# A graph network's first layer as one stage: norms by pieces, label tiles by TensorE, rows block by block

## The chip, the cores and the metric

The kernel runs on one core of a Trainium2 chip. The time is that of the device in microseconds, first to last instruction of the program; the median of three runs of the kernel before is 1589.75 us (1589.04 to 1591.48).

## The reference, cut to what matters

Four graph layers follow one another, each with a layer norm and a residual. Only the first and the start of the second are touched:

```python
h = jnp.maximum(_layernorm(x, axis=-1), 0.0)          # x: 5000 x 128
adj1 = adj * (y @ y.T)                                 # y: one-hot labels, 16 classes; adj: 5000 x 5000 of 0 and 1
adj1 = adj1 / jnp.maximum(jnp.sum(jnp.abs(adj1), axis=1, keepdims=True), 1e-12)
x = x + 0.9 * (adj1 @ h) + 0.1 * h0
h = jnp.maximum(_layernorm(x, axis=-1), 0.0)          # second layer
x = x + _mamba(norm(relu(adj @ h @ gcn_w + gcn_b)), ...)
```

## The kernel before, in words

Rows are padded to 5120: 40 tiles of 128 (T), or 10 blocks of 512 output rows (NB, W). A block's piece of the adjacency is 128 partitions x 40 tiles x 512 columns; it is worked in 10 chunks (NCH) of 4 tiles, 1 MB of fp32 each, in a ring of 5 buffers.

There is no scheduler: each engine has its own program, written by hand, and runs it in order; semaphores join them. Stages are blocks that end in a barrier of all engines. `setup` loads x and the labels, makes the identity and looks for a label entry that is neither 0 nor 1. `aggregate_masked` does layer 1; `mixer` does layer 2.

`aggregate_masked` first builds labels as numbers, by column (`label_col`) and by row (`label_row`, L247), then the norm (`layernorm`) over all 40 tiles: statistics (L135, L139), root (L158, L160, L113 to L116), Relu by ScalarE into `agg` (L164), and two fp16 halves of it into `hh` (L150, L152). Only then does the loop over blocks run. In it, for a chunk k:

- SyncE loads chunk k into `adj` when its ring slot has been read by both readers (L232).
- ScalarE counts nonzero entries (Sign, L258, with an accumulator read), and issues the store of the compact fp8 bits to DRAM (L261).
- VectorE turns the chunk to fp8 bits (L303), masks chunk k-1 (L293: `same` and `bits`), and compares labels for chunk k, one instruction for each of 4 tiles (L311).
- TensorE gathers: 16 matmuls of 257 columns (L351): high half, low half, and a column of ones that gives the row sum.

At a block's end everything drains: the last mask, the last gather, ScalarE copies the low sums (L265), VectorE adds them to the high ones and makes the inverse (L319 to L326), GpSimd scales and adds h0 and x (L368 to L378). The next block's first conversion stands behind that on VectorE; its loads were issued as slots came free.

`mixer` starts with the norm of all 40 tiles again (same helper), and its TensorE reads `hh` group by group.

## Time and profile before

| what | value |
|---|---|
| median of three runs | 1589.75 us |
| the profiled execution's own time | 1590.58 us |
| its span | 1586.5 us |
| mean granted TensorE clock | 0.906 |
| VectorE busy | 1192.9 us (75%) |
| TensorE busy | 1135.4 us (72%) |
| ScalarE busy | 775.1 us (49%) |
| HBM read, written | 269.29 MB, 29.49 MB |

Of the span, 0 to 55 us are setup, labels and the first norm; 55 to 465.4 the ten blocks of layer 1; 465.4 to 490 the last rows, a barrier and the second norm; then come the mixer, the third layer and the fourth. Averages over the span mix these stages, so the stage is read by windows and by the timeline.

### The profile page before, as it was taken

Reading aid. Unit: us, or ns where it says so; the run is one execution under the profiler, and the core shown is the slowest. Engines: PE = TensorE matmul, PEld = TensorE weight load, DVE = VectorE, ACT = ScalarE, POOL = GpSimd, SP = SyncE. Lnnn points to the kernel's source line nnn. Section 1 sums busy time; section 2 is a strip of 40 time slices with the busy share of each in tenths; the row PEclk is TensorE's granted clock in tenths of the full one; section 3 lists DMA queues with packets and bytes.
Section 4 is the critical chain, followed back from the end, with each engine's and each line's share of the span. In section 5 each row is a group of like instructions: output and inputs, shape, how many; then the busy total and the mean of one; then the engine's idle time right before and its main releaser. Section 6 shows DMA issues by size and latency. Waiting matters only on the chain. (4 is left out here: it accounts for less than half of the span.)

```text
span 1586.5 us, 21138 instructions
## 1 busy us (share of the span) xinstructions
PE 1135.4 (72%) x5556; PEld 646.3 (41%) x5556; DVE 1192.9 (75%) x1956; ACT 775.1 (49%) x1205; POOL 692.6 (44%) x530
## 2 busy tenths in 40 slices
PE   1355555554446889999899989999887732099995
PEld 0244333433332333444344434444333332088885
DVE  4889999999984278898889888888999846713332
ACT  4745455555544546565555646464664243213333
POOL 0011221121121387787878777877889523300000
PEclk9978888888887999999999999999998956599998
DMA  6588888888843365655556555656455200055551
GB/s 215 204 316 321 315 328 318 321 319 321 319 179 107 116 202 168 195 179 184 178 173 179 181 176 170 203 163 211 136 169 164 88 1 1 6 183 162 162 166 50
DMA packets 109340, 299.46 MB, mean 189 GB/s; under 512 B 13176, under 2 KB 13824, under 8 KB 96320
## 3 DMA queue, kind: packets, MB, share of 16 engines
q1 hardware_dynamic: 93440, 269.99, 51.3%
q10 hardware_dynamic: 15840, 28.84, 4.7%
q8 instruction: 17, 0.28, 0.1%
q14 instruction: 43, 0.35, 0.1%
HBM read 269.29 MB, written 29.49 MB: 188 GB/s over the span
## 5 line engine op out<-in xcount | busy, mean ns | idle before, releaser
L759 POOL TENSOR_TENSOR bx_fast<-dtu_fast,bbc_fast 128x512 f32<-128x512 f32 x320 | 417.7, 1334 | 1.9 <-POOL dtu_fast L744 1.0
L949 DVE TENSOR_TENSOR_SCAN hs_fast<-ps,state_fast,bx_fast 128x512 f32<-128x512 f32 x320 | 399.5, 1269 | 10.6 <-issue 6.3
L351 PE MATMUL ps<-h_halves,masked 128*128 128x257 f16 x1600 | 219.5, 298 | 217.1 <-DVE masked L293 217.1
L1123 PE MATMUL ps<-agg,ident 128*128 128x512 f32 x640 | 332.7, 609 | 3.8 <-DVE yg_fast L965 3.8
L910 ACT ACTIVATE ps<-dts_fast,decay_fast 128x512 f32<-128x512 f32 x320 | 217.4, 688 | 222.4 <-DVE hs_fast L949 220.9
L351 PEld LDWEIGHTS ps<-h_halves,masked 128*128 128x128 fp8e4 x1600 | 163.4, 106 | 273.5 <-issue 240.8
L258 ACT ACTIVATE sign_out<-adj 128x2048 bf16<-128x2048 uint32 x100 | 191.0, 1910 | 143.9 <-DVE bits L303 143.2
L471 PE MATMUL ps<-h_halves,bits_l 128*128 128x257 f16 x1600 | 179.0, 275 | 67.1 <-DMA bits_l<-adj_compact 67.1
L1053 PE MATMUL ps<-bits_fast,h_halves 128*128 128x512 fp8e4 x800 | 208.6, 385 | 25.0 <-DVE h_halves L152 24.6
L471 PEld LDWEIGHTS ps<-h_halves,bits_l 128*128 128x128 fp8e4 x1600 | 157.0, 98 | 89.0 <-issue 67.3
L311 DVE TENSOR_SCALAR same_label<-label_now,label_col 128x512 fp8e4<-128x512 bf16 x400 | 190.1, 535 | 0.0
L957 DVE TENSOR_TENSOR agg<-hs_fast,ps 128x512 f32<-128x512 f32 x240 | 159.1, 663 | 33.2 <-PE ps L1112 32.6
L1123 PEld LDWEIGHTS ps<-agg,ident 128*128 128x128 f32 x640 | 123.3, 195 | 89.6 <-issue 53.7
L751 POOL TENSOR_TENSOR agg<-hs_fast,cbc_fast 128x512 f32<-128x512 f32 x80 | 101.8, 1273 | 131.4 <-DVE hs_fast L949 87.9
L1053 PEld LDWEIGHTS ps<-bits_fast,h_halves 128*128 128x128 f16 x800 | 78.1, 99 | 169.9 <-issue 110.1
L368 POOL TENSOR_SCALAR h_block<-h_block 128x512 f32<-128x512 f32 x10 | 25.7, 2574 | 248.5 <-DMA h_block<-in_L_gnn_h 248.5
L303 DVE TENSOR_SCALAR bits<-adj 128x2048 fp8e4<-128x2048 f32 x100 | 129.6, 1296 | 4.3 <-issue 3.9
L1112 PE MATMUL ps<-c_parts_fast,pick_fast 96*128 96x512 bf16 x240 | 94.3, 393 | 53.4 <-DVE agg L957 50.0
L1112 PEld LDWEIGHTS ps<-c_parts_fast,pick_fast 96*128 96x128 bf16 x240 | 23.7, 99 | 142.8 <-DVE agg L957 96.6
L498 DVE TENSOR_TENSOR tail_s_blk<-ps,low_l 128x256 f32<-128x256 f32 x20 | 8.2, 420 | 97.9 <-ACT low_l L486 97.9
L1069 PE MATMUL ps<-h_transposed_fast,w_tap_fast 128*128 128x512 f32 x160 | 77.8, 611 | 2.4 <-ACT h_transposed_fast L829 2.2
L371 POOL TENSOR_TENSOR agg<-agg,l_r 128x512 f32 x10 | 10.4, 1040 | 138.9 <-DVE l_r L326 138.9
(269 smaller groups left out, 1172.3 us busy)
## 6 DMA issues: line engine op xcount, KB each, us to landing
adj<-in_adj SPq DMA_DIRECT2D x100, 1024.0 KB, 7.0
bbc_fast<-bc_rows SPq DMA_DIRECT2D x320, 256.0 KB, 3.6
adj_compact<-bits ACTq DMA_DIRECT2D x100, 256.0 KB, 6.2
bits_fast<-adj_compact SPq DMA_DIRECT2D x80, 320.0 KB, 3.9
bits_l<-adj_compact SPq DMA_DIRECT2D x40, 640.0 KB, 4.0
cbc_fast<-bc_rows SPq DMA_DIRECT2D x80, 256.0 KB, 3.3
x_cur<-in_x SPq DMA_DIRECT2D x1, 2560.0 KB, 10.6
h_block<-in_L_gnn_h SPq DMA_DIRECT2D x10, 256.0 KB, 7.1
```

The lines of the kernel that those rows point to most:

```text
L258: act.activation(junk[:, k % 2, :], adj[:, k % RING, :].bitcast(U32), ACT.Sign, accum_out=m.nz[:, bass.ds(ib * NCH + k, 1)]).then_inc(coun ...
L303: dve.tensor_scalar(bits[:, r, :], adj[:, r, :], 1.0, None, ALU.is_equal, saturate=False).then_inc(bits_ready, 1)
L311: eq = dve.tensor_scalar(same[:, k % 2, j * W:(j + 1) * W], label_now[:, :], label_col[:, k * CH + j, 0:1], None, ALU.is_equal, saturate=F ...
L351: mm = pe.matmul(m.acc[it // 2][:, it % 2, 0:HW], masked[:, k % MR, at:at + P], m.hh[:, k * CH + j, 0:HW], start=(k + j == 0), stop=(k == ...
L471: mm = pe.matmul(m.acc[2 * par + it // 2][:, it % 2, 0:HW], bits[:, k, j * W + it * P:j * W + (it + 1) * P], m.hh[:, k * QT + j, 0:HW], st ...
L759: pool.tensor_tensor(bx[:, u % RG, :], dtu[:, q, u // ST, :], bbc[:, u % 4, :], ALU.mult).then_inc(bx_ready, 1)
L910: act.activation(da_bank[u % 3], dts[:, q, u // ST, :], ACT.Exp, scale=decay[:, u:u + 1]).then_inc(a_ready, 1)
L949: dve.tensor_tensor_scan(hs[:, u % RG, :], da_bank[u % 3], bx[:, u % RG, :], state[:, u:u + 1], ALU.mult, ALU.add).then_inc(scan_done, 1)
L957: dve.tensor_tensor(ps[:, u % RG, :], hs[:, u % RG, :], c_bank[at % 2], ALU.mult).then_inc(p_ready, 1)
L1053: mm = pe.matmul(agg_bank, m.hh[:, t, half * D:(half + 1) * D], bits[:, k % 4, (t % SL) * W:(t % SL + 1) * W], start=(i == 0), stop=(i == ...
L1112: pe.matmul(c_bank[at % 2], pick[:, n * P:(n + 1) * P], c_parts[:, q, :], start=True, stop=True).then_inc(c_ready, 1)
L1123: pe.matmul(y_bank, m.ident[:, :], ps[:, u % RG, :], start=(n == 0), stop=(n == ST - 1)).then_inc(p_used, 1)
```

## The change

`setup` and `aggregate_masked` become one function, `first_layer`, without a barrier between them, and the norm of layer 2 leaves `mixer`.

- x comes in 5 pieces of 8 tiles, ahead of the first adjacency chunks on SyncE's queue; the labels on ScalarE's. Statistics, root, Relu and halves are done per piece; in block 0 they stand between its chunks. The Newton steps of the root go to GpSimd, 7 small instructions a piece.
- Of a block's 40 label comparisons 12 (the last tile of a chunk, the last two in chunks 8 and 9) become a matmul of the one-hot labels with 512 columns (TensorE, into one of two banks) and a copy to fp8 `same` (ScalarE). The number row `label_row` goes; a block's row comes from a matmul (L486) and a copy (L295).
- The loop is shifted: block 0 is written out, then 9 passes. A block's last mask and gather stand in the next block's first chunk, and its sums are copied (`evict`), finished by VectorE (`finish_*`), normed and stored as fp16 halves in `agg` during chunks 1 to 8 of the next block. After block 9 all of that stands alone.
- `mixer` has no norm, reads `agg`, and takes its scratch from `hh`. The ones column of `hh`, which the later layers' gathers read, is written again by GpSimd in the third layer.
- The check for odd label entries reads labels laid out by node over 128 partitions.

```diff
-            with act.Fori(0, NB) as ib:
...
-                act.activation(label_now[:, :], label_row[:, bass.ds(ib * W, W)], ACT.Copy).then_inc(now_ready, 1)
...
+                    if k == 0:
+                        act.wait_ge(row_full, ib + 1)
+                        act.wait_ge(compared, ib * NCH + 1)
+                        act.activation(label_now[:, :], m.acc[3][:, 1, :], ACT.Copy).then_inc(now_ready, 1)
...
+                    act.wait_ge(chunk_masked, ib * NCH + (k + 1))
+                    for n, j in enumerate(TILES_AT[k]):
+                        at = tiles_before(k) + n
+                        act.wait_ge(label_full, ib * TILES + (at + 1))
+                        act.nop(nofuse=True)
+                        act.activation(same[:, k % 2, j * W:(j + 1) * W], m.acc[2][:, at % 2, :], ACT.Copy, saturate=False).then_inc(tile_ready, 1)
...
+                    if before is not None:
+                        if k == 1:
+                            evict(before)
+                        if k == 4:
+                            root_next(before)
+                        if k == 6:
+                            rectify_next(before)
...
+            def finish_sums(b):
+                dve.wait_ge(evicted, b * 2 + 2)
+                dve.wait_ge(h0_in, b * 16 + 16)
+                dve.wait_ge(x_stored, b + 1)
+                dve.scalar_tensor_tensor(out=x_now[:, :, :], in0=h0[:, :, :], scalar=0.1, in1=m.x[:, tile_rows(b), :], op0=ALU.mult, op1=ALU.add).then_inc(finish_step, 1)
+                dve.tensor_scalar(inv[:, :], sums[:, :, 2 * D], L1_FLOOR, HS / 0.9, ALU.max, ALU.mult).then_inc(finish_step, 1)
+                dve.tensor_tensor(total[:, :, :], sums[:, :, 0:D], sums[:, :, D:2 * D], ALU.add).then_inc(finish_step, 1)
...
+                    for j in range(CH - len(TILES_AT[k])):
+                        eq = dve.tensor_scalar(same[:, k % 2, j * W:(j + 1) * W], label_now[:, :],
+                                               label_col[:, k * CH + j, 0:1], None, ALU.is_equal, saturate=False)
...
+            def body(ib, before):
+                for k in range(NCH):
+                    labels(ib, k)
+                    if k:
+                        gather(ib, k - 1)
+                    elif before is not None:
+                        gather(before, NCH - 1)
...
-                    if first(ib) and half == 0 and t % GT == 0:
-                        pe.wait_ge(halves_ready, t // GT + 1)
...
-                    mm = pe.matmul(agg_bank, m.hh[:, t, half * D:(half + 1) * D], bits[:, k % 4, (t % SL) * W:(t % SL + 1) * W],
+                    mm = pe.matmul(agg_bank, m.agg[:, t, half * D // 2:(half + 1) * D // 2].bitcast(FP16), bits[:, k % 4, (t % SL) * W:(t % SL + 1) * W],
```

ScalarE, one chunk inside the loop of the kernel before (chunk 3 of a block: Sign, then the issue of the store):

```order
L258 ISA [waits counted,adj_in3]
L258 ACTIVATE sign_out,count_nonzero<-adj 128x2048
L260 REGISTER_ALU
L261 ISA [waits bits_ready]
L261 DMA adj_compact<-bits 128x1024
```

And chunk 1 with what follows it in the changed kernel (`sums` is the copy of the previous block's accumulators):

```order
L299 ACTIVATE sign_out,count_nonzero<-adj 128x2048
L302 REGISTER_ALU
L305 REGISTER_ALU [waits chunk_masked]
L307 ACTIVATE same_label<-ps 128x512 [waits label_full]
L308 REGISTER_ALU
L311 ISA [waits bits_ready]
L311 DMA adj_compact<-bits 128x1024
L276 ISA
L279 ACTIVATE sums<-ps 128x514 [waits x_done,masked_used]
L279 ACTIVATE sums<-ps 128x514
```

A tile copy stands between Sign and the store's issue, and it waits for a mask and for a matmul; the copy of the sums left the block's end for the next block's chunk 1.

VectorE at the end of a block before (mask of chunk 9, then the sums from PSUM, with nothing of the next block between):

```order
L293 TENSOR_TENSOR masked<-same_label,bits 128x512 [waits masked_used,bits_ready,compared]
L316 ISA [waits masked_used]
L319 ISA [waits low_ready,x_step]
L319 TENSOR_TENSOR agg<-ps,low_part 128x256
L321 TENSOR_SCALAR l_r<-ps 128x2
```

And in chunk 2 of the next block in the changed kernel:

```order
L424 TENSOR_SCALAR bits<-adj 128x2048 [waits adj_in2,bits_out2]
L382 ISA
L383 ISA [waits evicted]
L385 ISA [waits x_stored,h0_in]
L385 SCALAR_TENSOR_TENSOR x_now<-h_block,x_cur 128x512
L386 TENSOR_SCALAR l_r<-sums 128x4
L387 TENSOR_TENSOR total<-sums 128x512
L371 REGISTER_ALU
L372 REGISTER_ALU [waits bits_ready]
L373 REGISTER_ALU [waits compared]
L376 TENSOR_TENSOR masked<-same_label,bits 128x512 [waits tile_ready,masked_used]
```

The sums are finished from SBUF, one block later, ahead of a mask that TensorE waits for.

TensorE in the changed loop (chunks 0 and 1: label row, label tile, and the gather of the chunk before):

```order
L486 MATMUL ps<-yt,code 128x512
L489 ISA
L491 MATMUL ps<-yt 128x512 [waits tile_ready]
L494 ISA
L503 MATMUL ps<-h_halves,masked 128x257 [waits chunk_masked]
L503 MATMUL ps<-h_halves,masked 128x257 x15
L489 REGISTER_ALU
L491 MATMUL ps<-yt 128x512 [waits tile_ready]
L494 ISA
L496 REGISTER_ALU [waits chunk_masked]
L503 MATMUL ps<-h_halves,masked 128x257 [waits evicted]
```

Before, this loop held gathers alone. Now the label matmul of a chunk stands behind the gather of two chunks earlier.

## Rows read from the trace of the kernel before

**Rows 1.** The page's 40 slices: busy tenths of VectorE and of the DMA engines.
```profile
DVE  4889999999984278898889888888999846713332
...
DMA  6588888888843365655556555656455200055551
```

**Rows 2.** Windows: stretch, us, busy PE PEld DVE ACT POOL, clock, DMA share, GB/s.
```profile
93.90:465.40 371.50, 195.49 (x1440) 145.92 (x1440) 342.34 (x594) 188.85 (x205) 64.06 (x36) 0.85 0.82 310
101.00:134.00 33.00, 21.60 (x159) 16.34 (x160) 31.15 (x55) 16.02 (x16) 1.78 (x1) 0.88 0.96 368
465.40:490.00 24.60, 0.01 (x1) 0.01 (x1) 14.90 (x94) 7.66 (x19) 11.61 (x11) 0.60 0.34 100
```

**Rows 3.** Timeline: start, us, engine line op xcount [idle <-releaser], before the loop.
```profile
6.06 5.48 DVE L106 SCALAR_TENSOR_TENSOR y_junk<-yt_chk 16x5120 bf16<-16x5120 f32 x1 [4.97 <-DMA yt_chk<-in_L_gnn_y]
...
16.95 4.47 ACT L244 ACTIVATE yt<-yt 16x5120 bf16<-16x5120 f32 x1 [3.40 <-DMA yt<-in_L_gnn_y]
...
23.33 7.82 DVE L135 BATCH_NORM_STATS2 stats_l<-x_cur 128x6 f32<-128x128 f32 x40
...
31.19 2.74 DVE L139 BATCH_NORM_AGGREGATE mv_l<-stats_l 128x2 f32<-128x6 f32 x40
...
37.16 15.49 ACT L164 ACTIVATE agg<-x_cur,shift_l,rstd_l 128x128 f32<-128x128 f32 x40 [1.19 <-DVE shift_l L144]
...
41.10 1.23 DVE L152 TENSOR_TENSOR h_halves<-agg,h_halves 128x1024 f16<-128x1024 f32 x1
```

**Rows 4.** Timeline of one chunk late in block 1.
```profile
126.47 1.66 DVE L311 TENSOR_SCALAR same_label<-label_now,label_col 128x512 fp8e4<-128x512 bf16 x4
126.64 1.91 ACT L258 ACTIVATE sign_out<-adj 128x2048 bf16<-128x2048 uint32 x1 [1.31 <-DVE bits L303]
...
126.69 1.92 PE L351 MATMUL ps<-h_halves,masked 128*128 128x257 f16 x16 [1.40 <-DVE masked L293]
128.06 1.21 DVE L303 TENSOR_SCALAR bits<-adj 128x2048 fp8e4<-128x2048 f32 x1
...
129.19 0.68 DVE L293 TENSOR_TENSOR masked<-same_label,bits 128x512 uint32<-128x512 uint32 x1
129.43 0.36 ACTq L261 DMA_DIRECT2D adj_compact<-bits  x1
```

**Rows 5.** Timeline from block 1 to block 2.
```profile
134.89 0.63 ACT L253 ACTIVATE label_now<-label_row 128x512 bf16 x1
...
135.41 1.91 ACT L258 ACTIVATE sign_out<-adj 128x2048 bf16<-128x2048 uint32 x1
...
138.55 3.69 DVE L311 TENSOR_SCALAR same_label<-label_now,label_col 128x512 fp8e4<-128x512 bf16 x4
...
142.16 1.22 DVE L303 TENSOR_SCALAR bits<-adj 128x2048 fp8e4<-128x2048 f32 x1
```

**Rows 6.** Timeline: ScalarE in the second chunk of block 0.
```profile
59.09 0.37 ACTq L261 DMA_DIRECT2D adj_compact<-bits  x1
...
59.65 1.91 ACT L258 ACTIVATE sign_out<-adj 128x2048 bf16<-128x2048 uint32 x1 [0.66 <-ACT sign_out L258]
```

**Rows 7.** Windows, as rows 2: the gather after an idle stretch.
```profile
102.80:106.10 3.30, 3.30 (x16) 2.32 (x17) 3.30 (x7) 1.98 (x3) 0.00 (x0) 0.50 0.95 314
```

**Rows 8.** Timeline: last rows of layer 1, start of the mixer.
```profile
470.01 1.26 POOL L378 TENSOR_TENSOR x_cur<-x_cur,agg  x1 [0.15 <-POOL x_cur L375]
...
471.90 0.10 POOL L725 MEMSET eps_fast<- 128x1 f32 x1
...
472.21 1.76 SPq L675 DMA_DIRECT2D bits_fast<-adj_compact  x4
...
490.02 19.54 PE L1053 MATMUL ps<-bits_fast,h_halves 128*128 128x512 fp8e4 x80 [24.61 <-DVE h_halves L152]
...
509.69 0.60 ACT L801 ACTIVATE agg<-ps 128x512 f32<-128x512 f32 x1 [8.97 <-PE ps L1053]
```

**Rows 9.** The page's DMA issues: median us to landing.
```profile
bits_fast<-adj_compact SPq DMA_DIRECT2D x80, 320.0 KB, 3.9
```

More of the change, by code:

```diff
@@ new lines, in root_group, with root_next, rectify @@
+            def root_group(g):
+                at = slice(g * GT, (g + 1) * GT)
+                root(g, lnv[:, at], y0[:, at], mv[:, at, 1])
+            def root_next(b):
+                root(b + T // GT, lnv_now[:, :], y0_now[:, :], mv_now[:, :, 1])
+            def rectify(g):
+                act.wait_ge(shift_ready, g + 1)
+                if g >= 2:
+                    act.wait_ge(halves_ready, g - 1)
+                for t in range(GT):
+                    of = slice(g * GT + t, g * GT + t + 1)
+                    last = act.activation(h[:, g % 2, t, :], m.x[:, g * GT + t, :], ACT.Relu, scale=rstd[:, of], bias=shift[:, of])
+                last.then_inc(h_ready, 1)
+                act.wait_ge(h_ready, g + 1)
+                act.activation(m.hh[:, g * GT:(g + 1) * GT, 0:D], h[:, g % 2, :, :], ACT.Copy).then_inc(high_ready, 1)
@@ new lines, in rectify_next @@
+            def rectify_next(b):
+                act.wait_ge(shift_ready, b + (T // GT + 1))
+                act.wait_ge(halves_ready, b + T // GT)
+                act.activation(m.x[:, tile_rows(b), :], x_now[:, :, :], ACT.Copy).then_inc(x_stored, 1)
+                for it in range(BT):
+                    last = act.activation(h[:, 0, it, :], x_now[:, it, :], ACT.Relu, scale=rstd_now[:, it:it + 1],
+                                          bias=shift_now[:, it:it + 1])
+                last.then_inc(h_ready, 1)
+                act.wait_ge(h_ready, b + (T // GT + 1))
+                act.activation(high(b), h[:, 0, 0:BT, :], ACT.Copy).then_inc(high_ready, 1)
@@ L267, in _ @@
+            blocks(act, body)
+            evict(NB - 1)
+            root_next(NB - 1)
+            rectify_next(NB - 1)
         @block.vector
@@ new lines, in finish_inverse, with finish_rows @@
+            def finish_inverse(b):
+                dve.wait_ge(finish_step, b * STEPS + 2)
+                dve.reciprocal(inv[:, :], inv[:, :]).then_inc(finish_step, 1)
+            def finish_rows(b):
+                dve.wait_ge(finish_step, b * STEPS + 4)
+                for it in range(BT):
+                    last = dve.scalar_tensor_tensor(out=x_now[:, it, :], in0=total[:, it, :], scalar=inv[:, it:it + 1],
+                                                    in1=x_now[:, it, :], op0=ALU.mult, op1=ALU.add)
+                last.then_inc(x_done, 1)
@@ L307, in _ @@
                         dve.nop(nofuse=True)
-                    else:
-                        mask(ib, k - 1)
-                    for j in range(CH):
+                    for j in range(CH - len(TILES_AT[k])):
                         eq = dve.tensor_scalar(same[:, k % 2, j * W:(j + 1) * W], label_now[:, :],
@@ L313, in _ @@
                     eq.then_inc(compared, 1)
[L314 to L326 removed]
+                    if before is not None and k == 2:
+                        finish_rows(before)
+            for g in range(3):
+                group_stats(g)
+            label_columns()
+            blocks(dve, body)
+            mask(NB - 1, NCH - 1)
+            finish_sums(NB - 1)
+            finish_inverse(NB - 1)
+            finish_rows(NB - 1)
+            finish_stats(NB - 1)
+            finish_moments(NB - 1)
+            finish_low(NB - 1)
+            dve.wait_ge(halves_ready, T // GT + NB)
         @block.tensor
@@ new lines, in scale_and_shift @@
+                assert count[0] == NORM_STEPS
+                pool.sem_inc(shift_ready, 1)
+            for g in range(T // GT):
+                at = slice(g * GT, (g + 1) * GT)
+                scale_and_shift(g, mv[:, at, :], var[:, at], neg_mean[:, at], y0[:, at], tmp[:, at], rstd[:, at], shift[:, at])
+            with pool.Fori(0, NB) as b:
+                scale_and_shift(b + T // GT, mv_now, var_now[:, :], neg_mean_now[:, :], y0_now[:, :], tmp_now[:, :], rstd_now[:, :],
+                                shift_now[:, :])
```

356 lines of the change are left out of this document (207 added, 149 removed).

## The prediction

> **What bounds the kernel now.** The 40 slices come first: VectorE stands at 8 and 9 tenths from the second slice to the eleventh, and so do the DMA engines [rows 1]. That is layer 1. The windows tell more. Nine blocks take 371.5 us, 41.3 each; in them VectorE is busy for 342.3 of the 371.5, ScalarE for 188.9, and the DMA engines have a share of 0.82 [rows 2]. In the good part of a block (101 to 134 us) the DMA share is 0.96 at 368 GB/s [rows 2]. So two resources are nearly full inside a block, and both have a hole at its end.
>
> The timeline of a chunk shows who paces it [rows 4]: four compares start 1.59 us ahead of the conversion (0.40 each), that starts 1.13 ahead of the mask, and the mask takes 0.68, of which some 0.08 overlap the next compare: 1.59 + 1.13 + 0.60 = 3.32 us, with no gap. Ten of these are 33.2, so 8.1 us of a block's 41.3 are its end. Two things are in there. The gather must finish before ScalarE can go on, after which the first Sign runs at 135.41 [rows 5]. And the first four compares of the new block take 3.69 us instead of 1.66 [rows 4, 5], beside the GpSimd operations that scale and add the rows.
>
> Around the loop: the first Sign of block 1 starts at 93.9, the last gather ends at 465.4, and the mixer's first matmul starts at 490.0, with TensorE idle for all the 24.6 between [rows 2, 8]. These three marks carry the sum.
>
> **Block 0.** Before, it had to wait for the whole norm. Now its pieces stand between chunks on ScalarE, which paces this block. The labels, asked for first, were there at 6.06 [rows 3]; now they share the engines with x, I take 8 (6 to 12). The cast takes 4.47, two roots some 1, the GpSimd steps 1 more: the first Relu at 14.6. A piece is 8 Relus at 15.49/40 = 0.387, 3.1 us, and a copy of 1024 columns, 1.0 (two of the 0.60 of 512 less overlap [rows 8]), 4.2 in all. Two pieces and the third root: 23.5; the label copy 0.6, and chunk 0 with its tile 2.7: 26.8. Chunks 1 to 3 take 4.2 + 2.7 and twice a root, 21.7: 48.5. Chunks 4 to 7 go at 2.93 (VectorE, below), 8 and 9 at 3.3, and the last fp16 half (1.23 [rows 3]) and the label check cost VectorE about 1: 68. VectorE's statistics of a piece are (7.82 + 2.74)/5 = 2.1 us [rows 3] and lie beside this; DMA has to bring x and about 15 chunks by then, some 22 MB, which at 370 GB/s is 60 us, also beside it. So block 1 starts at 68 instead of 93.9 (64 to 75).
>
> **A block in the loop,** three budgets.
> VectorE: eight chunks with three compares are 3.32 - 0.40 = 2.92, two with two are 2.52: 28.4. Added: x with h0 and the total, 0.68 each by the mask, which has two inputs of 512 words too [rows 4], the inverse and its reciprocal 0.35, four row updates at about 0.2, statistics (7.82 + 2.74)/10 = 1.06, the low half 0.62: 4.2. With the loop's turn and a dozen handovers, 33.5.
> DMA: unchanged bytes, 10.49 MB of adjacency, 2.62 of bits, 0.26 of h0: 13.37 MB. At 368/0.96 = 383 GB/s full, 34.9.
> ScalarE: Sign takes 1.91 [rows 4], with its accumulator read about 2.0 (188.9 us over 90 chunks is 2.10, the block ends' copies included [rows 2]). The whole cycle Sign, issue, Sign was 2.66 once [rows 6], of which 0.37 is the DMA's issue on its sequencer and 0.2 what follows it. Now a tile copy stands between: 12 of them at 0.6 are 7.2. Label row 0.6, sums 2 x 0.6, root 0.6, and the norm's part (x back 0.6, four Relus 1.55, the high half 0.6, handovers) 2.9: 5.3. If the issue is hidden behind the tile copy, which is in the datapath then, the block is 20.1 + 7.2 + 5.3 + about 0.5 = 33.1; if none is, 10 x 2.66 + 7.2 + 5.3 = 39.1. The trace shows the sequencer running ahead: the label copy is busy from 134.89 to 135.52, and the Sign behind it, which has waits of its own, starts at 135.41 [rows 5]. I take it as mostly hidden. The Trainium skill says the like (Perfetto Trace Analysis, Sequencer Loop: an engine instruction is pushed into a queue for the engine, a control instruction the sequencer starts itself); by that rule the first figure holds, and no row here has an issue beside a busy ScalarE to show it.
>
> So nothing is under 35, and three budgets within 2 us of each other get in each other's way. Walking the loop I find three places. Chunk 3: VectorE does the sums ahead of mask 1, the gather follows, and the label matmul behind it, so ScalarE waits 1 to 2 us for tiles 3 and 4; VectorE doesn't. Chunk 6: ScalarE is away for 2.9 us and VectorE waits about 0.9 for the tile. Chunks 8 and 9: two tiles each make ScalarE 3.3 against VectorE's 2.5, 0.7 each. That is about 2.3 on VectorE's 33.5, and a little for loads that arrive late at a DMA share of 0.95: 36.8 a block, against 41.3. Nine: 331.
>
> TensorE has 16 matmuls in 1.92 and a label matmul of about 0.4 a chunk [rows 4, 8], well inside. After an idle stretch the clock granted is 0.50, that is 1.2 GHz, and 16 take 3.30 [rows 7]; the drains that brought it there go.
>
> **From the last block to the mixer.** The last mask and gather come after ScalarE's last tile: 3 us. Then the chain that has no cover: sums 1.3, x, inverse and total 1.5, reciprocal 0.3, rows 0.9, statistics and moments 1.3, root 0.6, five GpSimd steps, x back and Relu 2.1, high 0.7, low 0.7. A small GpSimd instruction isn't in the trace; the nearest is a memset of one column, 0.10 [rows 8], from above the 1.26 of one with 512 columns [rows 8]; with the wait between them I take 0.3 each, 1.5. Sum 10.9, 11 with the end. Barrier 0.9 (471.27 to 472.21 [rows 8]), and the mixer's first bits land 3.9 us after their issue [rows 9], with 0.4 for that: 5.1. The norm that stood here (its statistics, Relus and first half kept TensorE until 490.0) is gone. The mixer's other loads and GpSimd's mask table lay beside the norm; their first reader comes 19.7 us after the first matmul [rows 8], so they would have to take more than 19 us from the barrier to be seen.
>
> **Sum.** 68 + 331 + 3 + 11 + 5 = 418 for the mixer's first matmul, instead of 490.0: 72 us less. The memset in the third layer is under 0.5 us. The profiled execution took 1590.6, 0.8 over the median of the runs; so 1519 by it, 1518 to 1519 by the median. Of the 72, block 0 gives 26, the nine blocks 40, the transition 6.
>
> One rule speaks against it. Compares take twice as long beside GpSimd work [rows 5], and here GpSimd gets seven steps a block in the middle of VectorE's stream, five of them between the root in chunk 4 and the Relus in chunk 6, where ScalarE would stand still. If each step waited out one conversion (1.21) they would take 6.5 us; two chunks later is 7.3, so it just fits, and costs nothing in the loop; with ScalarE late by 1 us a block it would be 9 us more. The Trainium skill gives the reason (SBUF — State Buffer, two separate sides: VectorE and GpSimd share a port pair as an exclusive lock, and the loser waits for the whole instruction); by that rule the sum is the 1528 that these rows give.
>
> **The rivals.**
> *ScalarE becomes the bound* (its issues aren't hidden, or its waits for label tiles add up): 39.1 to 41.3 a block, 9 x 2.3 to 4.5 = 21 to 41 us more: 1540 to 1560. For it: no row shows an issue beside a busy ScalarE, and it gets the most new work. Against: the overlap in rows 5.
> *DMA alone is the bound*, with the waits inside its shadow: 34.9 a block, 17 less: 1502.
> *The mixer doesn't start earlier*, since something else than the norm holds it (its constants, the mask table): up to 14 us more, 1532. The row of its first matmul names the half from VectorE as what released it, so I hold it small.
> *Slower: the label tiles put the engines in lockstep.* TensorE's queue has the label matmul of chunk k+1 behind the gather of k-1, which waits for a mask, which waits for ScalarE's tile. Mask 0.7, gather 3.3 at the low clock [rows 7], label 0.4, tile 0.6 and four handovers of 0.15: 5.6 us. It is walked once in two chunks, as both tile banks and `same` buffers are double, so 2.8 a chunk and inside the 3.7. If it is walked once a chunk, a block is 56 us, and the time 1519 + 9 x 19 = 1690. Slower than before it is from 44.8 us a block on (72/9 + 36.8), 4.5 a chunk. Against it: the tile copy waits for the mask of two chunks before, by the order's waits.
>
> **How the numbers follow.** Forecast (35.5 to 38.5 a block) 0.50; ScalarE the bound 0.24; DMA alone 0.12; lock or a held mixer 0.07; no gain that can be measured 0.02; lockstep or the like 0.05. A measurement of this kernel tells 0.2%, 3 us, from no change. The forecast's own range is 1507 to 1534; two in ten may be left out, so it goes to the DMA floor below and most of the ScalarE case above: 1498 to 1557. Faster 0.93, same 0.02, slower 0.05.
>
> **What would show it.** The mixer's first matmul near 418; the first Sign of block 1 near 68; blocks of 36 to 38 us with a DMA share over 0.92; no compare of 3.69; Sign starts 2.7 us apart or so where the tile copy is in between, with the store's issue inside the copy. ScalarE the bound: it is busy or issuing all the time, and VectorE waits for tile copies in most chunks. The forecast is wrong if a block is over 39 or the clock granted in the loop is near 0.5.

## The result, and the profile after

| | before | after |
|---|---|---|
| median of the runs, us | 1589.51 (1589.04 to 1591.48, 4 runs) | 1494.35 (1490.90 to 1495.13, 4 runs) |
| ratio, 95% interval | 1 | 0.9395 [0.9378, 0.9412] |
| the profiled execution and its span, us | 1590.6, 1586.5 | 1490.9, 1489.3 |
| block 1 starts | 93.9 | 66.7 |
| one block of the loop | 41.3 | 34.6 |
| last gather of the layer ends | 465.4 | 380.7 |
| mixer's first matmul | 490.0 | 396.3 |

In five more rounds on another chip the changed kernel had 1494.11 us and a ratio of 0.9402 [0.9389, 0.9415]. The forecast was 1519 with a range from 1498: the kernel is faster than that. Of the 95 us, 94 are there when the mixer's first matmul starts: block 0 gives 27 of them (26 was forecast), the nine blocks 60 (40), the transition 7 (6). Behind that mark the work is the same.

The page's slices answer to [rows 1]. One is 37 us now, and layer 1 fills ten instead of twelve.

```profile
DVE  6899999999206798988898889888999556522223
...
DMA  8899999998326565655565656564555000255551
```

The windows answer to [rows 2] (stretch, us, busy PE PEld DVE ACT POOL with their instructions, granted clock, DMA share, GB/s): one block, nine blocks, block 0, and the stretch between the last gather and the mixer.

```profile
101.30:136.00 34.70, 25.84 (x173) 17.14 (x173) 33.10 (x66) 30.23 (x45) 7.73 (x7) 0.90 1.00 390
66.70:378.00 311.30, 224.46 (x1554) 150.49 (x1551) 295.52 (x584) 272.22 (x387) 53.41 (x63) 0.93 0.97 375
0.00:66.70 66.70, 31.48 (x203) 19.01 (x204) 48.72 (x144) 54.64 (x91) 12.58 (x43) 0.87 0.83 306
380.70:396.30 15.60, 0.03 (x1) 0.01 (x1) 4.54 (x17) 5.67 (x11) 4.77 (x13) 0.57 0.13 40
```

VectorE is busy for 33.1 of the 34.7 us of a block and ScalarE for 30.2. Before it was 342.3 of 371.5 over nine blocks for VectorE and 188.9 for ScalarE [rows 2]: VectorE has lost 5 us of work a block, ScalarE has got 9, and the hole at the block's end is gone. Where VectorE's other 1.7 us are, the waits say (engine, line waited for, releaser: us in total over nine blocks, times, longest).

```profile
ACT same_label L307 <- PE ps L491: 24.2, 25, 2.5
...
DVE masked L376 <- PE ps L503: 5.6, 17, 0.4
ACT label_now L295 <- PE ps L486: 5.3, 9, 1.5
DVE x_now L385 <- ACT sums L279: 4.3, 9, 0.5
ACT x_cur L267 <- POOLq L534: 3.9, 8, 0.5
DVE same_label L452 <- ACT label_now L295: 2.1, 9, 0.7
DVE masked L376 <- ACT same_label L307: 2.1, 9, 0.2
```

In these nine blocks none of VectorE's waits is for a load. ScalarE waits more than VectorE does, and that costs little: it has 30.2 us of work in 34.7.

The timeline around the next norm's GpSimd steps and the Relus (start, us, engine line op, out<-in, count, [idle before <-releaser]) is used twice below.

```profile
118.11 0.21 ACT L244 ACTIVATE y_now<-lnv_now 128x4 f32<-128x4 f32 x1
...
118.46 1.98 POOL L79 TENSOR_TENSOR tmp_now<-y_now 128x4 f32<-128x4 f32 x1 [0.56 <-ACT y_now L244]
118.56 1.22 DVE L424 TENSOR_SCALAR bits<-adj 128x2048 fp8e4<-128x2048 f32 x1
...
119.70 0.69 DVE L376 TENSOR_TENSOR masked<-same_label,bits 128x512 uint32<-128x512 uint32 x1
...
120.30 1.27 DVE L452 TENSOR_SCALAR same_label<-label_now,label_col 128x512 fp8e4<-128x512 bf16 x3
...
121.38 1.99 POOL L82 TENSOR_TENSOR rstd_now<-tmp_now,y_now 128x4 f32<-128x4 f32 x1
...
123.51 0.25 POOL L543 TENSOR_TENSOR shift_now<-neg_mean_now,rstd_now 128x4 f32<-128x4 f32 x1
123.96 0.63 ACT L267 ACTIVATE x_cur<-x_now 128x512 f32 x1 [0.49 <-POOLq L534]
```

One slow stretch is left in every block. TensorE waits for the copy of the sums ahead of the gather of chunk 0 (nine times in nine blocks, 3.55 to 4.1 us each). In the block shown here the gather then runs at a granted clock of 0.50, 1.2 GHz, and takes 3.60 us instead of 1.92; in each of blocks 1 to 8 one or two gathers take 2.5 to 3.6. ScalarE waits for the label tile that is queued behind it (PE is TensorE, ACT is ScalarE).

```profile
107.31:110.91 3.60, 3.60 (x17) 2.29 (x17) 3.42 (x10) 1.74 (x2) 0.00 (x0) 0.50 1.03 429
...
107.31 3.60 PE L503 MATMUL ps<-h_halves,masked 128*128 128x257 f16 x16 [3.55 <-ACT sums L279]
...
111.54 0.60 ACT L307 ACTIVATE same_label<-ps 128x512 fp8e4<-128x512 f32 x1 [2.49 <-PE ps L491]
```

At the block's turn there is no drain left; the rows answer to [rows 5]. The first compares take 1.27 for three, 0.42 each, as in the middle of a block, where it was 3.69 for four.

```profile
135.31 0.69 DVE L376 TENSOR_TENSOR masked<-same_label,bits 128x512 uint32<-128x512 uint32 x1 [0.43 <-PE ps L503]
135.47 0.60 ACT L295 ACTIVATE label_now<-ps 128x512 bf16<-128x512 f32 x1 [0.48 <-PE ps L486]
135.96 1.90 ACT L299 ACTIVATE sign_out<-adj 128x2048 bf16<-128x2048 uint32 x1
136.14 0.34 ACTq L311 DMA_DIRECT2D adj_compact<-bits  x1
...
136.17 1.28 DVE L452 TENSOR_SCALAR same_label<-label_now,label_col 128x512 fp8e4<-128x512 bf16 x3 [0.17 <-ACT label_now L295]
```

### The profile page after: what moved, and what is told of

It reads as the page before. It is cut to its first block and busy times, and to the rows that moved or that the text cites. A ratio compares the mean times of both kernels' runs of the same rounds, so it can differ in the third digit from the quotient of the medians.

```text
span 1489.3 us, 22217 instructions
## 1 busy us (share of the span) xinstructions
PE 1164.5 (78%) x5676; PEld 650.9 (44%) x5676; DVE 1114.1 (75%) x1839; ACT 849.6 (57%) x1364; POOL 688.7 (46%) x597
## 5 line engine op out<-in xcount | busy, mean ns | idle before, releaser
L1291 PE MATMUL ps<-h_halves,ident 128*128 128x512 f32 x640 | 332.7, 609 | 5.0 <-DVE yg_fast L1135 5.0
L646 PE MATMUL ps<-h_halves,bits_l 128*128 128x257 f16 x1600 | 178.9, 275 | 67.3 <-DMA bits_l<-adj_compact 67.3
L1221 PE MATMUL ps<-bits_fast,agg 128*128 128x512 fp8e4 x800 | 206.8, 382 | 15.7 <-DMA bits_fast<-adj_compact 15.6
L1127 DVE TENSOR_TENSOR h_halves<-hs_fast,ps 128x512 f32<-128x512 f32 x240 | 159.2, 664 | 33.0 <-PE ps L1280 32.4
L1291 PEld LDWEIGHTS ps<-h_halves,ident 128*128 128x128 f32 x640 | 123.0, 195 | 90.8 <-issue 51.2
L925 POOL TENSOR_TENSOR h_halves<-hs_fast,cbc_fast 128x512 f32<-128x512 f32 x80 | 102.1, 1276 | 127.3 <-DVE hs_fast L1119 83.4
L1221 PEld LDWEIGHTS ps<-bits_fast,agg 128*128 128x128 f16 x800 | 77.7, 98 | 158.7 <-issue 98.3
L424 DVE TENSOR_SCALAR bits<-adj 128x2048 fp8e4<-128x2048 f32 x100 | 122.1, 1221 | 3.0 <-DMA adj<-in_adj 3.0
L452 DVE TENSOR_SCALAR same_label<-label_now,label_col 128x512 fp8e4<-128x512 bf16 x280 | 119.0, 480 | 3.8 <-ACT label_now L295 3.8
L307 ACT ACTIVATE same_label<-ps 128x512 fp8e4<-128x512 f32 x120 | 68.6, 591 | 27.0 <-PE ps L491 24.2
L376 DVE TENSOR_TENSOR masked<-same_label,bits 128x512 uint32<-128x512 uint32 x100 | 68.7, 687 | 15.8 <-issue 7.0
```

The costliest lines, as they stand in the source:

```text
L424: dve.tensor_scalar(bits[:, r, :], adj[:, r, :], 1.0, None, ALU.is_equal, saturate=False).then_inc(bits_ready, 1)
L452: eq = dve.tensor_scalar(same[:, k % 2, j * W:(j + 1) * W], label_now[:, :], label_col[:, k * CH + j, 0:1], None, ALU.is_equal, saturate=F ...
L646: mm = pe.matmul(m.acc[2 * par + it // 2][:, it % 2, 0:HW], bits[:, k, j * W + it * P:j * W + (it + 1) * P], m.hh[:, k * QT + j, 0:HW], st ...
L1127: dve.tensor_tensor(ps[:, u % RG, :], hs[:, u % RG, :], c_bank[at % 2], ALU.mult).then_inc(p_ready, 1)
L1221: mm = pe.matmul(agg_bank, m.agg[:, t, half * D // 2:(half + 1) * D // 2].bitcast(FP16), bits[:, k % 4, (t % SL) * W:(t % SL + 1) * W], st ...
L1291: pe.matmul(y_bank, m.ident[:, :], ps[:, u % RG, :], start=(n == 0), stop=(n == ST - 1)).then_inc(p_used, 1)
```

## The experiments

Sixteen runs, all in the table but two: the kernel before with less GpSimd work, and the changed kernel once more. The first twelve are single executions, so their times are good to some 3 us. But the start of each block can be read in every trace (the label copy, L295 in the changed kernel), and it repeats to 0.01 us where nothing is disturbed: 66.21, 100.84, 135.47, 170.09 in the changed kernel. The period of a block, the mean of the eight between block 1 and block 9, is what I compare. It is that of the one execution that was traced.

| run | time, us | period, us | block 1 starts |
|---|---|---|---|
| changed kernel | 1494.35 | 34.63 | 66.2 |
| half of each load | 1493.27 | 34.63 | 66.7 |
| 256 KB more a chunk | 1527.28 | 38.12 | 66.5 |
| all compares on VectorE | 1519.10 | 37.42 | 65.9 |
| drain at the block's start | 1516.22 | 37.50 | 69.9 |
| whole norm first | 1501.18 | 34.63 | 72.3 |
| one compare less a chunk | 1523.83 | 37.71 | 66.8 |
| the same, GpSimd's steps on VectorE | 1486.88 | 34.37 | 66.7 |
| the same, Relus a chunk later | 1491.15 | 34.15 | 67.0 |
| changed kernel, GpSimd's steps on VectorE | 1498.83 | 34.96 | 67.1 |
| 16 tiles by TensorE | 1508.77 | 36.49 | 67.3 |
| 16 tiles, GpSimd's steps on VectorE | 1504.25 | 36.08 | 67.3 |
| changed kernel, Relus a chunk later | 1499.49 | 35.34 | 67.5 |
| block 0's halves on VectorE | 1492.63 | 34.77 | 64.2 |
| both of the last two | 1496.04 | 35.23 | 64.0 |

**Are the loads the bound?** Two runs, one with half of the adjacency's bytes in blocks 1 to 9 (the other half is what the buffer held), one with an extra transfer in each chunk.

```diff
-                    at = slice(k * KC, (k + 1) * KC)
+                    wide = KC if isinstance(ib, int) else KC // 2
+                    at = slice(k * KC, k * KC + wide)
...
-                    sp.dma_start(adj[:, k % RING, :], src).then_inc(adj_in[k % RING], 16)
+                    sp.dma_start(adj[:, k % RING, 0:wide], src).then_inc(adj_in[k % RING], 16)
```

> The changed kernel with only the first half of each adjacency chunk loaded in blocks 1 to 9 (the other half is what an earlier chunk left). All engines have the same work, the loop's loads are 5.2 MB a block instead of 10.5. Theory A (VectorE): block 34.6 us as it is, time 1490 to 1496. Theory B (DMA): the block falls to what VectorE needs without waits, 33 us, time 1476 to 1483, and conversions start earlier.

The window of one block:

```profile
101.35:136.00 34.65, 24.79 (x174) 16.62 (x173) 33.05 (x66) 30.32 (x44) 8.02 (x7) 0.95 0.76 234
```

At 234 GB/s instead of 390 the block takes the same 34.63 us. The other direction:

```diff
+                    sp.dma_start(extra[:, k % RING, :], x_rows[:, 0:BT, :].rearrange("p t d -> p (t d)")).then_inc(adj_in[k % RING], 16)
...
-                    act.wait_ge(adj_in[k % RING], (ib * (NCH // RING) + (k // RING + 1)) * 16)
+                    act.wait_ge(adj_in[k % RING], (ib * (NCH // RING) + (k // RING + 1)) * 32)
```

> The changed kernel with a further 256 KB load beside each adjacency chunk (2.6 MB a block more, 16.0 MB in all, read by nobody); results as the reference. It shows the ceiling of the DMA engines. Theory B (386 GB/s in the loop is the ceiling): a block takes 41.4 us, time 1550 to 1560. Theory A (386 is only what VectorE asks for; the ceiling is 420 or over, as in one short window of the kernel before): 38 us or less, time at most 1530, and only then do conversions wait for loads.

A window in the loop:

```profile
101.10:141.00 39.90, 24.72 (x174) 16.65 (x173) 34.15 (x67) 32.02 (x45) 8.01 (x7) 0.96 1.03 416
```

The new wait, as the view of waits has it:

```profile
DVE bits L426 <- DMA extra<-in_x: 40.2, 42, 1.9
```

Here the loads are the bound, and the DMA engines move 416 GB/s. So in this loop the ceiling is 416, not the 383 that the prediction had from 368 GB/s at a share of 0.96. The changed kernel's 13.37 MB a block would take 32.1 us at it; they take 34.63 because VectorE does.

**Is it VectorE?** All compares back on VectorE, ScalarE without the tiles:

```diff
-    TILES_AT = tuple((CH - 1,) if k < NCH - 2 else (CH - 2, CH - 1) for k in range(NCH))
+    TILES_AT = tuple(() for k in range(NCH))
```

> The changed kernel with all 40 label compares on VectorE, no label matmuls and no tile copies; results as the reference. Theory A: 12 compares at 0.40 come back on the engine that bounds, less about 0.5 of waits for tiles: block 38.9 to 39.4, time 1531 to 1540. Theory B: VectorE's 33.0 + 4.8 = 37.8 is over the DMA's 34.6, so the block is 37.8, time 1521 to 1525.

```profile
140.38:252.70 112.32, 69.77 (x483) 50.10 (x483) 112.17 (x233) 72.72 (x94) 21.58 (x21) 0.88 0.96 356
```

VectorE is busy for 112.17 of 112.32 us. Twelve compares at 0.40 are 4.8; with the 33.0 of the changed kernel that is 37.8, and the period is 37.4. The tiles on TensorE and ScalarE bring 2.8 us a block, less than the work they take off, for with them come the 1.7 us of waits. Theory A had let most of those waits stay and said 38.9 to 39.4; theory B's 37.8 is nearer, but its reason, loads as the bound at 34.6, fell with the first of the two runs above.

**The drain and GpSimd's row work.** The sums are copied and finished at the start of the next block, as the kernel before has it, all else as in the changed kernel; and, from the other side, the kernel before with GpSimd's row operations on a few columns (so x isn't right).

```diff
                     if k == 0:
+                        if before is not None:
+                            evict(before)
                         act.wait_ge(row_full, ib + 1)
...
                         mask(before, NCH - 1)
+                        finish_sums(before)
+                        finish_inverse(before)
+                        finish_rows(before)
```

> The changed kernel with a block's sums copied and finished (ScalarE's copy, VectorE's x, total, reciprocal and rows) at the very start of the next block, directly behind the last mask, so that both engines wait for the last gather again; the norm's steps stay where they are. Results as the reference. If the prediction's reading of the block's end is right, the wait is the last gather 1.9, the copy of the sums 1.1 and handovers 0.3 on VectorE, 3.3 a block, less 0.5 for the wait in chunk 2 that goes: block 37.4, time 1518 to 1523. Rival: five loaded chunks are ahead, so later slack takes it back: block under 35.5, time under 1503.

```profile
141.90 1.92 PE L500 MATMUL ps<-h_halves,masked 128*128 128x257 f16 x16 [0.59 <-DVE masked L376]
143.75 0.39 PE L488 MATMUL ps<-yt 16*128 x1
143.94 1.09 ACT L279 ACTIVATE sums<-ps 128x514 f32<-128x514 f32 x2 [3.19 <-PE ps L500]
...
145.36 0.69 DVE L385 SCALAR_TENSOR_TENSOR x_now<-h_block,x_cur 128x512 f32<-128x512 f32 x1 [3.60 <-ACT sums L279]
```

VectorE stands for 3.60 us while the last gather and the copy run. The block takes 37.50 us for 37.4 expected: the drain costs 2.9 here.

```diff
-                pool.tensor_tensor(m.x[:, at, :], m.x[:, at, :], m.agg[:, at, :], ALU.add).then_inc(x_step, 1)
+                pool.tensor_tensor(m.x[:, at, 0:1], m.x[:, at, 0:1], m.agg[:, at, 0:1], ALU.add).then_inc(x_step, 1)
```

(and the three operations ahead of it likewise)

> The kernel before with GpSimd's four row operations of a block cut to a few columns (x is not updated rightly). It splits the block end of 8.1 us into the wait for the last gather and GpSimd's slowing of VectorE. The prediction's reading: conversion 1.9 instead of 1.2 and four compares 3.69 instead of 1.66 come from GpSimd: 2.7 us a block go, block 38.6, time 1560 to 1566. Rival: it is the cold start of the block itself (the label row just written, loads in flight): no change, 1586 to 1592.

```profile
132.26 1.67 DVE L311 TENSOR_SCALAR same_label<-label_now,label_col 128x512 fp8e4<-128x512 bf16 x4
```

It takes 1554.83 us, with blocks of 37.94 instead of 41.40; 2.7 us less a block was expected, and it is 3.5. The first four compares take 1.67 instead of 3.69 [rows 5]. So of the 8.1 us that a block was over its ten chunks, 3.5 were GpSimd's row work beside VectorE, which leaves 4.6 for the drain, by subtraction. The change removes both.

**Block 0.** The whole norm ahead of the chunks, within the changed kernel:

```diff
-                    if before is None and k < T // GT - 1:
...
+                    if before is None and k == 0:
+                        for g in range(T // GT):
+                            root_group(g)
+                        for g in range(T // GT):
+                            rectify(g)
```

> The changed kernel with the whole first norm (roots, Relus, halves of all five pieces) ahead of the first chunk instead of between the chunks of block 0. Results as the reference. ScalarE has the same instructions in block 0 in another order. If ScalarE paces block 0, as the prediction says, the first Sign of block 1 moves by what VectorE alone then needs in chunks 0 to 3 (2.9 against 2.6 of ScalarE) and the last half: 66.7 becomes 67 to 70, time within 4 us of 1494. Rival: the overlap of norm and chunks is what saved the time, and the start falls back by half of the 26 us, to 80: 1507.

Block 1's label copy starts at 72.3 instead of 66.2, and the loop is untouched at 34.63. That is more than was expected (67 to 70, and a time within 4 us; it is 7 us more) and far less than the rival's 80: the norm by pieces brings 6 us, not the 27 that block 0 gained. The rest came with the whole stage's new start: in both kernels the cast of y begins at 7.4 to 8.5 us, not at 16.95 [rows 3], and the first chunks are loaded beside it. That split of the rest I have not tested.

**Less VectorE work makes it slower.** If VectorE is the bound, one compare less in every chunk (its part of the mask keeps old values) must bring up to 0.40 x 10 us a block.

```diff
-                    for j in range(CH - len(TILES_AT[k])):
+                    for j in range(1 if before is not None else 0, CH - len(TILES_AT[k])):
```

> The changed kernel with one label compare fewer on VectorE in each chunk of blocks 1 to 9 (the compare of a chunk's first tile is left out, so that tile's mask is stale). DMA and ScalarE have the same work. Theory A, VectorE sets the block of 34.6 us (33.0 busy, 1.7 of waits): the block falls by up to 4.0, to where ScalarE (30.2 busy and its waits) stops it, 31.0 to 32.5 us, time 1462 to 1475. Theory B, the DMA engines set it (13.37 MB at 386 GB/s, share 1.0): the block stays at 34.6, time 1491 to 1496.

Both theories were wrong: 1523.83 us, 29 more than with the compare. The timeline shows where.

```profile
201.32 1.99 POOL L543 TENSOR_TENSOR shift_now<-neg_mean_now,rstd_now 128x4 f32<-128x4 f32 x1
...
203.50 0.63 ACT L267 ACTIVATE x_cur<-x_now 128x512 f32 x1 [2.03 <-POOLq L534]
...
206.69 0.69 DVE L415 TENSOR_TENSOR agg<-h_group,agg 128x512 f32 x1 [1.51 <-ACT agg L273]
...
208.94 0.69 DVE L376 TENSOR_TENSOR masked<-same_label,bits 128x512 uint32<-128x512 uint32 x1 [1.55 <-ACT same_label L307]
208.95 0.58 PE L491 MATMUL ps<-yt 16*128 x1 [3.32 <-ACT same_label L307]
...
209.78 3.60 PE L503 MATMUL ps<-h_halves,masked 128*128 128x257 f16 x16 [0.25 <-DVE masked L376]
```

VectorE's chunks are shorter, but two of GpSimd's steps still last 2.0 us each, so ScalarE stands for 2.03 us ahead of the Relus instead of 0.49. VectorE then waits 3.1 us for ScalarE's results, TensorE gets nothing for 3.3 us, and its next gather takes 3.60 us instead of 1.92, at a granted clock of 0.50. Behind it the two chunks with two tiles, whose label matmuls stand behind the gathers, run late, up to the label copy of the next block, for which VectorE waits up to 3.2 us. Over eight blocks VectorE waits 66 us for others, 8 a block instead of 1.7. I called this theory C and tested it in two ways: take the wait away, or move what waits.

```diff
+                        if k == 5:
+                            finish_scale(before)
...
-            with pool.Fori(0, NB) as b:
-                scale_and_shift(b + T // GT, mv_now, var_now[:, :], neg_mean_now[:, :], y0_now[:, :], tmp_now[:, :], rstd_now[:, :],
-                                shift_now[:, :])
```

(`finish_scale` is the same arithmetic in five VectorE instructions, 0.15 to 0.17 us each)

> The run with one compare fewer a chunk, and beside that the loop's seven small GpSimd steps (root to scale and shift of the next norm) as five VectorE instructions in chunk 5. Theory C: with less VectorE work the GpSimd steps wait longer (their slow ones took 2.0 us each, three a block instead of two), ScalarE stands before the Relus, TensorE idles 3 us, comes back at 1.2 GHz (22 of 86 gathers at 3.6 us instead of 10 of 89), and the block's last chunks run behind it. Without GpSimd in the loop the block is then what was first expected, 31.0 to 33.5 us, time 1462 to 1485. Theory D: the last two chunks with two tiles and the label row behind the gather put the engines in step by themselves; GpSimd is a bystander: block 35 to 38 as before, time over 1500.

```diff
-                        if k == 6:
+                        if k == 7:
                             rectify_next(before)
...
-                        if k == 8:
+                        if k == 9:
                             finish_low(before)
```

> The run with one compare fewer a chunk, and beside that the Relus of the next norm one chunk later (7 instead of 6, low half in 9 instead of 8); GpSimd's steps as they are. Theory C: ScalarE's wait of 2.0 us for GpSimd goes, most of the gain comes back: block 32 to 34.5, time 1472 to 1495, but GpSimd's slow steps stay 2 us long. Theory D: more ScalarE work nearer to the chunks with two tiles, no better: block 36 to 38, time 1510 to 1526.

1486.88 and 1491.15 us: either edit gives back what the missing compare had cost. So the chain from GpSimd's steps over the Relus is the cause, cut at two places. Theory C's numbers came only with the second edit (32 to 34.5 us a block); for the first it had said 31.0 to 33.5 and at most 1485 us. What part of the 3.1 us is TensorE's clock, no run separates. The window of one undisturbed block of the first:

```profile
134.96:168.40 33.44, 25.52 (x174) 17.03 (x173) 29.69 (x61) 29.93 (x43) 0.00 (x0) 0.90 1.00 403
```

VectorE and ScalarE both have some 30 us of work in 33.4 then, and neither is full. The block does not follow VectorE below this: of the 3.3 us taken off, 1.2 are gained here, and 0.3 on the mean of eight blocks, for two of them take 36.5, with more gathers at the low clock.

The two edits on the changed kernel itself, without the missing compare:

> The changed kernel with the loop's small GpSimd steps on VectorE alone (five instructions of about 0.2 us in chunk 5). Results as the reference. Theory C: VectorE has 1.1 us more and waits less (ScalarE no longer 0.5 us late in chunk 6, norm at the end 1 us shorter): block 34.6 to 35.6, time 1492 to 1502. If GpSimd also held VectorE up in the loop: block 33.5 to 34.5, time 1482 to 1491.

1498.83 us with a period of 34.96: 0.33 more, for 0.6 us more VectorE work (33.65 us busy in a block instead of 33.03). Here GpSimd's steps are harmless, and VectorE's work counts.

> The four Relus and the copies beside them stand in chunk 7 instead of 6 of each block, and VectorE's low halves in chunk 9 instead of 8; nothing else. Theory A (the loop is VectorE's 33.0 us busy and 1.7 us of handovers; ScalarE's 0.5 us wait for GpSimd at the Relus is hidden): period 34.5 to 34.7, 1492 to 1497 us, ratio to the changed kernel 0.999 to 1.001. Rival P (that wait and the chunks behind it are part of the 1.7 us): period 34.0 to 34.4, 1486 to 1491 us. Rival Q (two tiles a chunk from chunk 8 on then stand closer behind the Relus, TensorE waits over 3 us and comes back at 1.2 GHz): period 35 to 37, 1498 to 1515 us.

In five rounds 1499.49 us, ratio 0.9424 [0.9404, 0.9443] against 0.9402 [0.9389, 0.9415] of the changed kernel beside it. The two intervals overlap, so the times alone don't tell the two kernels apart, and the trace is of the slowest of the five executions; but in it every third block takes 36.1 us, the others 34.9, where the changed kernel has 34.63 in all. So the forecast of no change was wrong in the loop, and the third theory in part right: its 35 to 37 us came, but TensorE does not wait over 3 us for it. With the Relus in chunk 7 the two chunks with two tiles follow at once:

```profile
134.04 0.69 DVE L376 TENSOR_TENSOR masked<-same_label,bits 128x512 uint32<-128x512 uint32 x1 [0.80 <-ACT same_label L307]
...
134.88 2.98 PE L503 MATMUL ps<-h_halves,masked 128*128 128x257 f16 x16 [0.46 <-DVE masked L376]
...
138.53 0.60 ACT L295 ACTIVATE label_now<-ps 128x512 bf16<-128x512 f32 x1 [1.75 <-PE ps L486]
```

**More tiles.** 16 instead of 12, and that with GpSimd's steps on VectorE:

```diff
-    TILES_AT = tuple((CH - 1,) if k < NCH - 2 else (CH - 2, CH - 1) for k in range(NCH))
+    TILES_AT = tuple((CH - 2, CH - 1) if k in (0, 2, 5, 7, 8, 9) else (CH - 1,) for k in range(NCH))
```

> The changed kernel with 16 of a block's 40 label tiles by TensorE and ScalarE instead of 12 (two tiles in chunks 0, 2, 5, 7, 8, 9). Results as the reference. Theory A: VectorE has 1.6 us less, ScalarE 4 x 0.5 to 0.6 more (32.4 busy): block 33.3 to 34.3, time 1482 to 1491. Theory B: block unchanged, 1491 to 1496. A third: ScalarE's waits for label matmuls grow in chunks 2 and 3 and make it slower, 35 to 36, 1498 to 1507.

> Sixteen label tiles by TensorE and ScalarE, and the loop's small GpSimd steps on VectorE. Results as the reference. With 16 tiles alone a block took 36.9 us on the mean. Theory C: the slow GpSimd steps were its cause too, block 34 to 35.2, time 1485 to 1497. Theory D (label matmuls behind gathers): no better than 36, time 1503 or more.

1508.77 and 1504.25 us. Moving GpSimd's steps brings 4.5 us of the 14: for 16 tiles they are not the main cause, and theory C failed here. Theory D, label matmuls behind gathers (no better than 36 us, 1503 or more), has the numbers. (The 36.9 us for 16 tiles in its text is 36.49 by the label copies.) In the second run VectorE waits 16.2 us for tiles and 6.3 for the label copy in eight blocks; which step decides I have not isolated.

**A better block 0.** The high halves of the six groups and the cast of y on VectorE, which has room in block 0 alone; the last run adds the later Relus.

```diff
-                act.activation(m.hh[:, g * GT:(g + 1) * GT, 0:D], h[:, g % 2, :, :], ACT.Copy).then_inc(high_ready, 1)
...
+                dve.wait_ge(h_ready, g + 1)
+                dve.tensor_copy(m.hh[:, at, 0:D], h[:, g % 2, :, :]).then_inc(high_ready, 1)
```

> The changed kernel once more, timed against the kernel before on the chip of the other three, so that they can be compared in rounds. Every theory: 1490 to 1496 us, ratio 0.938 to 0.941; label_now of blocks 1 to 9 every 34.63 us from 66.2; mixer's first matmul at about 396.

> Block 0 alone is changed: the high halves of the six groups (6 x 1.06 us) and the cast of the y column (4.5 us, from 7.43) go from ScalarE to VectorE, which is busy 31.5 of block 0's 66.7 us less the loads' start; the second root stands behind the first group's Relus. Theory A (block 0 runs at ScalarE's pace until the last group, then at VectorE's; the loop is VectorE's 34.63 us whatever block 0 does): block 1 starts 4 to 9 us earlier, at 58 to 62 instead of 66.2, the loop's period stays 34.63, the time is 1485 to 1491 us. Rival L (the first loads set block 0, since 58 MB-scale loads run at 306 GB/s there and the chunks wait for them): block 1 starts at 64 to 67, time 1491 to 1495 us.

> Both of the above in one kernel. Theory A: the sum of the two, so 4 to 9 us under the changed kernel by block 0 and 0 +- 1 us by the loop: 1484 to 1492 us, within 1.5 us of the kernel with block 0 alone changed. Rival Q: 1490 to 1508 us.

The changed kernel 1494.11, with the edit 1492.63 (ratio 0.9376 [0.9363, 0.9388]), with both 1496.04 (0.9421 [0.9402, 0.9440]). Block 1 starts at 64.2 instead of 66.5, where I expected 4 to 9 us. Nothing is gained up to block 0's label copy, at 23.3 us in both: ScalarE waits 7.4 us for GpSimd's steps of the first two pieces. Behind it ScalarE isn't the pace any more (busy for 44.9 of the 64.2 us), and from chunk 4 on VectorE is. The rival that the first loads set block 0 has the right numbers (64 to 67, 1491 to 1495) but not the reason: in block 0 VectorE waits 0.9 us for an adjacency load. The loop gave 1 us back, at 34.77 a block, for which I have no cause. It is the fastest of the complete kernels by its median, by 1.5 us. The two intervals just miss each other, but the difference is half of what a measurement of this kernel can tell from no change.

## Why the prediction was wrong

Direction and the main mechanism held, VectorE's work as the pace and the drain gone; one term was too large, and the range rested on it.

**The failing step is "36.8 a block".** It was put together as VectorE's 33.5, 2.3 for three places where engines wait for each other, and 1 for loads that arrive late. The trace has 33.0, 1.6 to 1.7 and nothing. Nine times 34.63 are 312, not 331, and that is 19 of the 22 us by which the mixer's first matmul came early. The parts:

- Late loads (1.0): false. They do not exist: no wait of VectorE in the loop is for a load, and half the bytes change nothing. The prediction took a share of 0.96 for a full resource. The share says how long packets were under way, and 34.65 us at 234 GB/s still show 0.76, where 0.60 would be in proportion to the 390 GB/s at 1.00.
- The waits (2.3): too high, and the places only in part right. The 0.9 in chunk 6 are nothing: ScalarE waits 0.49 us ahead of the Relus, and VectorE feels nothing of it. The masks of the last chunks wait 0.23, 0.24 and 0.42 in the block from 135.47, 0.9 together and not 1.4. Another 0.65 stand where the sum had none: 0.48 for the sums and 0.17 for the label copy. ScalarE's wait for tile 3 is there, 1.6 to 2.5 us where 1 to 2 were forecast, behind the slow gather.
- VectorE's work (33.5): 0.5 too high.

**"DMA alone is the bound: 34.9" was no floor.** The time of that rival, 1502, and the low end of the range, 1498, stand on it. Measured are 34.63 us without any wait for a load, and 33.4 at 403 GB/s in a variant. A bound from a page's best window is a bound only if something waited there for the resource; in the window of [rows 2] VectorE was busy for 31.15 of 33.0 us and set the pace itself.

**The rest of the sum.** Block 0: 66.7 for 68; the cast was at 7.43 (8 was taken), the first Relu at 14.17 (14.6), the label copy at 22.95 (23.5). From the last block's end to its gather's: 2.3 for 3. The chain without cover, from 380.77 to 392.2: 11.4 for 11. The barrier to the first matmul: 4.2 for 5.1. With 311.7 for the loop these sum to 396.3. The last 3 us of the 25 between 1519 and 1494 are not in these terms: from the mixer's first matmul to the end of the span the traced executions took 1096.5 us before and 1093.0 after, for which I have no cause; the four executions of the changed kernel lie 4 us apart.

```profile
380.77 1.09 ACT L279 ACTIVATE sums<-ps 128x514 f32<-128x514 f32 x2 [3.38 <-PE ps L503]
...
387.29 0.20 POOL L80 TENSOR_TENSOR tmp_now<-tmp_now,var_now 128x4 f32<-128x4 f32 x1
...
388.62 0.63 ACT L267 ACTIVATE x_cur<-x_now 128x512 f32<-128x512 f32 x1 [2.14 <-POOLq L534]
...
393.27 1.77 SPq L849 DMA_DIRECT2D bits_fast<-adj_compact  x4
...
396.32 1.01 PE L1221 MATMUL ps<-bits_fast,agg 128*128 128x512 fp8e4 x2 [15.58 <-DMA bits_fast<-adj_compact]
```

**"The drains that brought it there go", of TensorE's clock: only in part.** In every block TensorE still waits 3.55 to 4.1 us for the copy of the sums, and one or two gathers there take 2.5 to 3.6 us. In this kernel no wait of VectorE follows from it.

**"The issue is hidden behind the tile copy, which is in the datapath then": right in effect.** ScalarE's queue issues the store while the engine is in a Sign:

```profile
66.70 1.90 ACT L299 ACTIVATE sign_out<-adj 128x2048 bf16<-128x2048 uint32 x1
66.90 0.36 ACTq L311 DMA_DIRECT2D adj_compact<-bits  x1
...
68.60 0.58 ACT L307 ACTIVATE same_label<-ps 128x512 fp8e4<-128x512 f32 x1
69.08 1.91 ACT L299 ACTIVATE sign_out<-adj 128x2048 bf16<-128x2048 uint32 x1
```

The cycle with a tile is 2.38 us (2.7 was foreseen): Sign, tile copy, and nothing for the issue. The rival in which ScalarE becomes the bound, at 39.1 us and more, needed the issue in that sum and fell with it. The Trainium skill's rule (Perfetto Trace Analysis, Sequencer Loop: control instructions are started by the sequencer itself, engine instructions are pushed to the engine's queue) agrees with these rows.

**GpSimd's steps: harmless here, and by little.** The prediction let them take up to 6.5 us beside the loop at no cost. From 118.46 to 123.76 they take 5.3, because two of the five last 2.0 us; alone each takes 0.20 (387.29). ScalarE waits 0.49 for them, hidden. The prediction then priced the failure of that cover at 9 us; with a compare less it was 29, since the wait went on to VectorE and TensorE. The first of the two begins 0.10 us ahead of VectorE's conversion and ends 0.05 us behind its mask. The Trainium skill's rule (SBUF — State Buffer, two separate sides: VectorE and GpSimd share a port pair under an exclusive lock, which whoever starts first keeps for the whole instruction) fits in part: one of the two stands, but it is GpSimd, which by its row had started first, and it stands through two instructions of VectorE, which have their usual 1.22 and 0.69. That it is the lock, no run here isolates.

**Lockstep** did not come in the changed kernel: tile waits of ScalarE are 24 us over nine blocks. But late tiles that hold VectorE are what the kernel is near to. Less VectorE work, later Relus or more tiles each bring them, at 0.7 to 3.1 us a block.

## What to carry to other kernels

A resource's best rate in a trace is a ceiling only where something waited for it; halve the bytes and add to them before calling it a floor. When several engines are each nine tenths full, take the fullest engine's work plus its own waits in the trace, and add nothing for the others unless a row shows it waiting for them. Such a sum of work and waits holds for the kernel whose trace it is from. In a loop of that kind each edit has to be tried, even one that only removes work: look at whom the shortened engine was giving time to catch up.

## What was not expected of the hardware

- GpSimd operations of four columns take 0.20 us alone, and in this loop between 0.23 and 2.4 us; the long ones, 1.5 and more, lie beside a conversion of 2048 columns and a mask on VectorE. GpSimd's operations of 512 columns cost VectorE in turn: four compares took 3.69 us beside them and 1.67 with them cut down.
- This core moved 416 GB/s (reads and writes together) where loads were the bound.
- Removing 4 us of work from the fullest engine made each block 3.1 us longer.
- After TensorE had idled for 3.3 us, 16 matmuls took 3.60 us at a granted clock of 0.50, against 1.92. One such stretch a block leaves no wait on VectorE in the changed kernel, which has it behind the copy of the sums; with a compare less there are two or three a block.
